# First graph layer of a two-layer graph network: (adj h) W0 in place of adj (h W0)

### What is the reference?

```python
h = relu(layernorm(x))                         # x: 256 nodes x 512, no affine
adj[src, dst] = 1; adj = adj + eye             # 4096 edges, set, not added
d = rsqrt(adj.sum(axis=1))
x = x + d[:, None] * adj * d[None, :] @ (h @ W0) + bias0
h = relu(layernorm(x))
# second layer: Chebyshev network of 5 terms
xn = layernorm(h) * gamma + beta
A[dst, src] += edge_weight                     # weighted adjacency
P = -dinv[:, None] * A * dinv[None, :]         # dinv from A's degrees
T0, T1 = xn, P @ xn;  Tk = 2 * P @ T(k-1) - T(k-2)
out = sum_k Tk @ cheb_W[k].T + cheb_b
x = x + xn @ lin_W.T + lin_b + leaky_relu(out, 0.01)
```

### What was edited?

The first layer takes the product in the other order. The scaled h, split into `h_hi` and `h_lo`, is the stationary operand and adj the moving one, so that (adj h) comes out transposed in `t_ps`, and it is then multiplied by W0 into `sup_ps`. The first layer's transposes of h are gone. Counting runs in one piece, and weighted chunks stand around the degrees and the aggregation (8), behind it (1), ahead of the second layer's turn (9), behind that (2), behind the first products with the first Chebyshev weight (2, chunks 20 and 21), and later (10). The cast copies `src_r` start in groups of four and no longer wait for W0, and the loads of the other weights wait for them. The lines left out below rename semaphores and tiles (`sup_hi`, `sup_lo` become `h_hi`, `h_lo`).

```diff
@@ -37,9 +37,9 @@
 K = 5
 EPS = 1e-5
 QUAD = 4
-SRC_GROUPS = [(0, 8), (8, 8), (16, 4), (20, 4), (24, 4), (28, 4)]
+SRC_GROUPS = [(0, 4), (4, 4), (8, 8), (16, 4), (20, 4), (24, 4), (28, 4)]
 SRC_RING = 16
-LOW_BY_ACT = [0, 1, 2, 3, 8, 9, 10, 11, 12, 13]
+LOW_BY_ACT = [0, 1, 2, 3, 8, 16, 17, 18, 19]
 
 
...
@@ -206,10 +206,10 @@
             w0_rows = w0.rearrange("(c p) f -> p c f", p=P)
             sp.dma_start(raw[:, 0, 0:PC], w0_rows[:, 0:PC]).then_inc(in_w0_first, 16)
             sp.dma_start(raw[:, 0, PC:DC], w0_rows[:, PC:DC]).then_inc(in_w[0], 16)
-            sp.wait_ge(in_w0_first, 16)
-            sp.wait_ge(in_w[0], 16)
             sp.dma_start(row_bias[:, 0:1], rows[:, 0:1]).then_inc(in_bias0, 16)
             sp.dma_start(col_gb[:], cols).then_inc(in_cols, 16)
+            for g in range(3):
+                sp.wait_ge(srcs[g], 16)
             for s in range(1, NW):
                 if s >= RAW:
                     sp.wait_ge(wlo_made, PIECE * (s - RAW + 1))
@@ -247,10 +247,11 @@
                 pool.dma_start(w_hi[W_SLOT[s]][:],
                                wt[s - 1].rearrange("(c p) f -> p c f", p=P)).then_inc(w_cast[s], 16)
 
-            pool.wait_ge(in_w0_first, 16)
-            pool.wait_ge(in_w[0], 16)
             src_group(0)
             src_group(1)
+            src_group(2)
+            pool.wait_ge(ew_hi_made, 1)
+            nc.gpsimd.tensor_tensor(ew_lo[:], ew[:], ew_hi[:].bitcast(F32), ALU.subtract).then_inc(ew_ready, 1)
 
             pool.wait_ge(half_made, 1)
...
             nc.gpsimd.tensor_tensor(dn[:], deg0[:], half_neg[:], ALU.pow).then_inc(dn_made, 1)
 
+            src_group(3)
             cast_high(1)
-            src_group(2)
+            src_group(4)
             pool.wait_ge(ve_made, 2)
             nc.gpsimd.tensor_tensor(rs[:, 1], ve[:, 1], half_neg[:], ALU.pow).then_inc(rs_made, 1)
 
-            for g in range(3, len(SRC_GROUPS)):
+            for g in range(5, len(SRC_GROUPS)):
                 src_group(g)
 
@@ -297,7 +299,7 @@
             def wdst(part, chunks):
 
                 scale, made = ((ew_hi[:].bitcast(F32), wdst_hi), (ew_lo[:], wdst_lo_act))[part]
-                act.wait_ge(ew_ready, 1)
+                act.wait_ge((ew_hi_made, ew_ready)[part], 1)
                 for c in chunks:
                     act.wait_ge(onehots, c + 1)
                     nc.scalar.activation(wdst_r[:, c, part], onehot[:, c // QUAD, 1, c % QUAD], ACT.Copy,
@@ -310,33 +312,31 @@
                 nc.scalar.activation(scratch[:], x_sb[:, h], ACT.Copy, scale=-1.0 / D,
                                      accum_out=x_nmean[:, h:h + 1]).then_inc(mean_made, 1)
                 act.wait_ge(mean_made, h + 1)
-                nc.scalar.activation(u[:, h], x_sb[:, h], ACT.Relu, bias=x_nmean[:, h:h + 1]).then_inc(u_made, 1)
-            high_of_w0(0)
-            for i in range(2):
-                act.wait_ge(turned, NH)
-                nc.scalar.activation(t_hi[:, 2 * i:2 * i + 2], t_ps[i][:].rearrange("p (c n) -> p c n", c=2),
-                                     ACT.Copy).then_inc(thi_made, 1)
-            high_of_w0(1)
-            for h in range(NH):
+                nc.scalar.activation(u[:, h], x_sb[:, h], ACT.Relu, bias=x_nmean[:, h:h + 1])
                 nc.scalar.activation(scratch[:], x_sb[:, h], ACT.Square, bias=x_nmean[:, h:h + 1],
                                      accum_out=x_sq[:, h:h + 1]).then_inc(sq_made, 1)
                 act.wait_ge(sq_made, h + 1)
+            act.wait_ge(in_ew, 16)
+            nc.scalar.activation(ew_hi[:], ew[:], ACT.Copy).then_inc(ew_hi_made, 1)
             wdst(0, range(4))
-            wdst(1, range(2))
+            wdst(1, range(4))
+            high_of_w0(0)
+            wdst(0, range(4, 8))
             act.wait_ge(deg_done, 1)
             nc.scalar.activation(deg0[:], deg_ps[:, 0:2 * NH].rearrange("p (h t) -> p h t", t=2)[:, :, 0],
                                  ACT.Copy).then_inc(deg_copied, 1)
-            wdst(1, range(2, 4))
-            wdst(0, range(4, 8))
+            wdst(0, range(8, 9))
+            wdst(1, range(8, 9))
             for h in range(NH):
                 act.wait_ge(sscale_made, 1)
-                act.wait_ge(sup_done, h + 1)
-                nc.scalar.activation(sup_hi[:, h], sup_ps[h][:], ACT.Copy,
-                                     scale=sup_scale[:, h:h + 1]).then_inc(suphi_made, 1)
-            for c in (8, 9):
-                wdst(0, range(c, c + 1))
-                wdst(1, range(c, c + 1))
-            wdst(0, range(10, 11))
+                nc.scalar.activation(h_hi[:, h], u[:, h], ACT.Copy,
+                                     scale=sup_scale[:, h:h + 1]).then_inc(hhi_made, 1)
+            high_of_w0(1)
+            for i in range(2):
+                act.wait_ge(aggt_done, i + 1)
+                nc.scalar.activation(t_hi[:, 2 * i:2 * i + 2], t_ps[i][:].rearrange("p (c n) -> p c n", c=2),
+                                     ACT.Copy).then_inc(thi_made, 1)
+            wdst(0, range(9, 18))
 
             act.wait_ge(mean1_made, 1)
             nc.scalar.activation(u[:, 0], x1[:, 0], ACT.Relu, bias=x1_nmean[:, 0:1]).then_inc(u1_made_act, 1)
@@ -346,14 +346,14 @@
                     act.wait_ge(sq1_made, h)
                 nc.scalar.activation(scratch[:], x1[:, h], ACT.Square, bias=x1_nmean[:, h:h + 1],
                                      accum_out=x1_sq[:, h:h + 1]).then_inc(sq1_made, 1)
-            wdst(1, range(10, 11))
-            for c in (11, 12, 13):
+            wdst(1, range(16, 18))
+            for c in (18, 19):
+                wdst(0, range(c, c + 1))
                 wdst(1, range(c, c + 1))
-                wdst(0, range(c, c + 1))
+            wdst(0, range(20, 21))
 
             act.wait_ge(in_cols, 16)
             act.wait_ge(xturned, NH)
-            act.wait_ge(sup_done, NH)
             for dest, made in ((t_hi, xhi_made_act), (t32, t32_made)):
                 for c in range(DC // 2):
                     nc.scalar.activation(dest[:, c], t_ps[c // 2][:, (c % 2) * N:(c % 2 + 1) * N], ACT.Identity,
@@ -365,11 +365,11 @@
                     act.wait_ge(y_done, NH * i + h + 1)
                     nc.scalar.activation(b32[k][:, h], z_ps[k][h][:], ACT.Copy).then_inc(b32_made, 1)
 
-            wdst(0, range(14, 18))
+            wdst(0, range(21, 24))
             high(2)
-            wdst(0, range(18, 22))
+            wdst(0, range(24, 27))
             b_copy(0, 4)
-            wdst(0, range(22, 32))
+            wdst(0, range(27, 32))
             high(3)
             for h in range(NH):
                 act.wait_ge(aw_done, h + 1)
@@ -452,55 +452,55 @@
 
             for c in range(2 * QUAD):
                 onehot_chunk(c)
-
-            dve.wait_ge(in_ew, 16)
-            nc.vector.tensor_copy(ew_hi[:], ew[:]).then_inc(ew_hi_made, 1)
-            onehot_quad(2)
-            dve.wait_ge(ew_hi_made, 1)
-            nc.vector.tensor_tensor(ew_lo[:], ew[:], ew_hi[:].bitcast(F32), ALU.subtract).then_inc(ew_ready, 1)
-            for g in range(3, EC // QUAD):
+            for g in range(2, EC // QUAD):
                 onehot_quad(g)
             dve.wait_ge(sq_made, NH)
             nc.vector.tensor_scalar(ve[:, 0], x_sq[:], 1.0 / D, EPS, ALU.mult, ALU.add).then_inc(ve_made, 1)
-            t_low(0)
-            add_bias(0)
             dve.wait_ge(eye_made, 1)
             for q in range(NH):
                 dve.wait_ge(counted, 1)
                 nc.vector.scalar_tensor_tensor(out=adj[:, q], in0=count_ps[q][:, 0:N], scalar=1.0,
                                                in1=eye[:, P - q * P:P - q * P + N], op0=ALU.min,
                                                op1=ALU.add).then_inc(adj_made, 1)
-            t_low(1)
+            wdst_low(4, 4)
             low(0, 0)
-            low(0, 1)
             dve.wait_ge(rs_made, 1)
             dve.wait_ge(dn_made, 1)
             nc.vector.tensor_tensor(sup_scale[:], dn[:], rs[:, 0], ALU.mult).then_inc(sscale_made, 1)
-            wdst_low(4, 4)
-            for h in range(NH):
-                dve.wait_ge(suphi_made, h + 1)
-                nc.vector.scalar_tensor_tensor(out=sup_lo[:, h], in0=sup_ps[h][:], scalar=sup_scale[:, h:h + 1],
-                                               in1=sup_hi[:, h].bitcast(F32), op0=ALU.mult,
-                                               op1=ALU.subtract).then_inc(suplo_made, 1)
+            add_bias(0)
+            for h in range(NH):
+                dve.wait_ge(hhi_made, h + 1)
+                nc.vector.scalar_tensor_tensor(out=h_lo[:, h], in0=u[:, h], scalar=sup_scale[:, h:h + 1],
+                                               in1=h_hi[:, h].bitcast(F32), op0=ALU.mult,
+                                               op1=ALU.subtract).then_inc(hlo_made, 1)
+            low(0, 1)
+            t_low(0)
             add_bias(1)
-
-
-            dve.wait_ge(dn_made, 1)
-            for h in range(NH):
-                dve.wait_ge(agg_done, h + 1)
```

(102 more changed lines are left out.)

### Where does the old version spend its time?

The page is one execution under the profiler, slowest core; times in us unless marked ns, Lnnn a source line. Parts: engine busy times, 40 slices in busy tenths (PEclk is TensorE's granted clock), DMA queues, the critical chain, the costliest instruction groups (busy, mean ns, idle before and its releaser), DMA issues.

```text
span 84.7 us, 1182 instructions
## 1 busy us (share of the span) xinstructions
PE 81.1 (96%) x398; PEld 65.3 (77%) x398; DVE 65.9 (78%) x113; ACT 48.1 (57%) x92; POOL 9.7 (11%) x20
## 2 busy tenths in 40 slices
PE   5999999999999999999999999999999999999970
PEld 3679877784887788888888888888788888888960
DVE  3799998997995899999999057690587598796670
ACT  6194999778799799999900190740545220220400
POOL 6100333440026202000000030000000000000000
PEclk9999999999999999999999999999999999999999
DMA  0885189999999972999600860003910000000033
GB/s 15 255 263 228 19 165 334 397 402 398 393 389 421 426 261 87 225 376 313 249 5 7 250 239 0 0 0 77 374 44 8 0 0 0 0 0 0 0 124 124
DMA packets 6805, 14.54 MB, mean 172 GB/s; under 512 B 784, under 2 KB 1040, under 8 KB 6800
## 3 DMA queue, kind: packets, MB, share of 16 engines
q1 hardware_dynamic: 5152, 9.23, 34.9%
q0 software_dynamic: 1648, 5.24, 17.8%
HBM read 9.75 MB, written 0.52 MB: 121 GB/s over the span
## 4 chain that ended last, share of the span: by engine, by line
PE 96%; DVE 1%; issue 0%
PE bank L708 30%; PE bank L749 17%; PE bank L827 13%; PE bank L797 11%; PE bank L660 10%; PE bank L815 3%; PE bank L672 3%; PE bank L763 3%; PE bank L678 2%; PE bank L733 2%; PE bank L724 1%; DVE res L654 1%; PE bank L837 0%; DVE warm L397 0%
## 5 line engine op out<-in xcount | busy, mean ns | idle before, releaser
L440 DVE TENSOR_TENSOR w_lo<-raw,w_hi 128x1024 fp32r<-128x1024 f32 x14 | 16.4, 1218 | 0.0
L749 PE MATMUL bank<-wdst_r,src_r 128*128 128x512 f32 x64 | 15.4, 392 | 0.0
L303 ACT ACTIVATE wdst_r<-onehot,ew_hi 128x256 fp32r<-128x256 bf16 x32 | 13.9, 500 | 0.0
L749 PEld LDWEIGHTS bank<-wdst_r,src_r 128*128 128x128 f32 x64 | 11.9, 188 | 2.5
L708 PE MATMUL bank<-w_hi,t_hi 128*128 128x512 f32 x52 | 13.5, 397 | 0.0
L708 PE MATMUL bank<-w_hi,t_lo 128*128 128x512 f32 x52 | 13.2, 394 | 0.0
L708 PEld LDWEIGHTS bank<-w_hi,t_lo 128*128 128x128 f32 x52 | 9.7, 188 | 2.2
L708 PEld LDWEIGHTS bank<-w_hi,t_hi 128*128 128x128 f32 x52 | 9.5, 188 | 2.2 <-issue 0.3
L295 ACT ACTIVATE w_hi<-raw 128x1024 fp32r<-128x1024 f32 x10 | 10.0, 1052 | 1.2 <-DMA raw<-wt 1.2
L797 PE MATMUL bank<-w_lo,t_hi 128*128 128x512 f32 x40 | 10.0, 391 | 0.0
L411 DVE TENSOR_TENSOR onehot<-iota,ed 128x512 bf16<-128x512 bf16 (+1 forms) x14 | 9.8, 762 | 0.0
(11 more groups left out here) (114 smaller groups left out, 109.9 us busy)
## 6 DMA issues: line engine op xcount, KB each, us to landing
raw<-wt SPq DMA_DIRECT2D x6, 1024.0 KB, 6.2
src_r<-onehot POOLq DMA_DIRECT2D x2, 1024.0 KB, 10.1
src_r<-onehot POOLq DMA_DIRECT2D x4, 512.0 KB, 5.2
raw<-w SPq DMA_DIRECT2D x2, 512.0 KB, 5.8
w_hi<-wt POOLq DMA_DIRECT2D x1, 1024.0 KB, 10.4
x_sb<-x SPq DMA_DIRECT2D x2, 256.0 KB, 2.9
row_bias<-rows SPq DMA_DIRECT2D x1, 512.0 KB, 12.2
row_bias<-rows SPq DMA_DIRECT2D x1, 256.0 KB, 2.7
```

Of the source, the lines that this page charges most:

```text
L303: nc.scalar.activation(wdst_r[:, c, part], onehot[:, c // QUAD, 1, c % QUAD], ACT.Copy, scale=scale[:, c:c + 1]).then_inc(made, 1)
L440: nc.vector.tensor_tensor(w_lo[slot][:, part], raw[:, s % RAW, part], w_hi[slot][:, part].bitcast(F32), ALU.subtract).then_inc(wlo_made, 1)
L749: mm = nc.tensor.matmul(aw_ps[m][:], src_r[:, c % SRC_RING, m * P:(m + 1) * P], wdst_r[:, c].rearrange("p t n -> p (t n)"), start=c == 0, ...
```

### How fast was the old version?

| what | value |
|---|---|
| median of 3 runs | 86.47 us (86.43 to 86.53) |
| profiled execution | 86.51 us |
| its span | 84.7 us |
| TensorE matmul (PE) busy | 81.1 us, 96% of the span |
| VectorE (DVE) busy | 65.9 us, 78% |
| ScalarE (ACT) busy | 48.1 us, 57% |
| GpSimd (POOL) busy | 9.7 us, 11% |

### What happened to the run time?

Change in run time: +12.7%.

The changed kernel took 97.42 us (median of 4 runs, 97.20 to 97.97) against 86.50 us for the kernel before: a ratio of 1.127, with a 95% interval of 1.123 to 1.132. It is 10.9 us slower. The span of the profiled execution went from 84.7 to 95.6 us.

A forecast was written before the change was run, and what follows sets the result against it. It took TensorE, almost without gaps, to set the end. The kernel before, the front, the wait for chunk 20 and the slower clock summed as 86.5 + 0 + 6.1 + 1.5 = 94.1 us; it predicted 94.0 us, between 91.9 and 95.6.

The forecast's parts named there:

- The wait for chunk 20: Behind the first products with the second weight, TensorE waits about 6.1 us for VectorE's low halves of chunks 20 and 21.
- The clock in the gap: While TensorE waits for chunk 20 the clock may fall; some 3 us of work at half speed adds about 1.5 us.
- The front comes out even: Before the second layer's weighted chunks 20 and 21, gains and waits were taken to cancel, entering the sum as 0.
- gained by the transposes: In the first layer, taking eight transposes out of TensorE's stream saves about 1 us.
- waiting in the counting: Counting, now with nothing between, waits about 1 us for VectorE's one-hot rows.
- around the second normalisation: TensorE loses about 0.5 us more in waits around the second normalisation.

### Why the prediction had the direction right and missed the range

It said 94.0 us, between 91.9 and 95.6; the kernel took 97.42 us against 86.50 us before. The main cause of the outcome is the one that it named. TensorE reaches weighted chunks 20 and 21 right behind the first products with the first Chebyshev weight, while VectorE makes their low halves only behind four `w_lo` operations of 4.62 us in all. With nothing else changed but these low halves made ahead of the second layer's t_hi, the kernel took 88.72 us: 8.7 of the 10.9 us.

- **The wait for chunk 20, forecast at 6.1 us, cost 6.9 us.** The mechanism held; the size was short. It is the 8.70 us of that run less the clock's 1.79 us, and TensorE's timeline shows idle time of 6.65 us there. Of the 0.55 us between the forecast and the timeline, 0.14 us passed from the end of the low halves, at 42.90 us, to TensorE's start, which the forecast left out. The other 0.4 us is VectorE's: it began its work behind the transposes 0.75 us after TensorE had gone on to the next chunks, before 0.34 us. What caused this isn't settled. The delay was 0.34 us with the two low halves made there, but also 0.33 us in one run with the low halves still late and only the subtraction moved.

- **The clock in the gap, forecast at 1.5 us, cost 1.79 us.** With 60 products of a zero tile put into the gap, so that TensorE stayed busy while the wait itself stayed, the kernel took 95.63 us, and the twelve products behind the gap took 2.98 us. Without them the granted clock was 0.50, 1.2 GHz, as TensorE began again, and the twelve took 4.71 us; before the change they took 2.78 us. The Trainium skill, in TensorE: Matmul & The Clock Gate, section What's actually happening, says that the array runs at half rate after idling and comes back to full rate by being busy. The trace agrees: 0.50, then 0.69 over the next stretch, then 1.00. The forecast took the clock from the first twelve counting matmuls, 2.56 us against 2.69 us for 24 later ones. They ran from 3.79 to 6.36 us, and the clock record in the trace of before begins only at 6.63 us, with 1.00 (the page's full clock ahead of that is no record); so their low clock is read from their length alone. They show a slow start, and not that a gap in mid-kernel slows the clock; that was a guess, and it held.

- **"The front comes out even" is the step that failed, and the range with it.** It cost 10.92 - 8.70 = 2.2 us, where the sum had 0; without it the time would have been 86.50 + 8.70 = 95.2 us, within the range. Of this, 1.14 us is the subtraction of `ew_hi` from the edge weights, which the change moves from VectorE to GpSimd. The forecast gave it no term, though the diff has it. On GpSimd it lasted 3.62 us, until 12.59 us, while VectorE made one-hot rows until 12.48 us without a break. ScalarE waited 2.08 us for it, then the degrees, the scale and the aggregation came late. With the subtraction put back on VectorE (0.18 us) the kernel took 96.22 us; with that and the earlier low halves together, 87.58 us. The Trainium skill, in SBUF — State Buffer, section Who interferes with whom, says that a VectorE instruction with two inputs in SBUF contends with a GpSimd instruction that reads SBUF. The trace agrees with that as far as it goes: the one-hot operation has two such inputs, and the GpSimd operation ended 0.11 us after the last of them. That this is why it took 3.62 us is not shown, as no run made the subtraction on GpSimd with VectorE idle.

- **The rest of the front is 1.08 us, about 0.5 us of which stood in the forecast's own terms.** It had about 1 us gained by the transposes against about 1 us of waiting in the counting and 0.5 us around the second normalisation. That is a loss of 0.5 us and not even, and the sum left it out. With both the early low halves and the subtraction on VectorE, counting lost 1.55 us to VectorE's pace, and 0.66 us was spent waiting for the low halves of chunks 14 and 15. The removed transposes had been worth 1.08 us in TensorE's stream. These three come to 1.13 us; they are read from that trace, and no run took them apart. The new order of the products was not shown to cost anything by itself.

The parts are differences of medians, so they add to the whole by construction: 6.91 + 1.79 + 1.14 + 1.08 = 10.92 us. The last one compares runs of two sets; against the kernel before in its own set, 86.58 us, it is 1.00 us.

### What carries over to other kernels?

When work is pulled forward on a saturated engine, follow each of its operands through the order of the engine that makes it, chunk by chunk: here a chunk number that moved from 14 to 20 in one stream met an operation left in its old place in another, and a 0.68 us operation cost 8.7 us. Charge a gap on TensorE with the clock as well as with its length: here 1.79 us on top of 6.65 us. And cost even the smallest operation that a diff moves to another engine, beside what its neighbours do at that moment: 32 columns took 0.18 us on one engine and 3.62 us on the other.

### What did the runs show of the hardware that wasn't expected?

A GpSimd operation on 128 x 32 elements lasted 3.62 us while VectorE ran its one-hot operations back to back. Four other small GpSimd operations of the same run, powers of 128 x 2 elements made while VectorE was idle, lasted 0.70 to 0.72 us. The longer one began amid VectorE's operations of 1.2 us and ended 0.11 us after the last of them. In the two other runs that kept it on GpSimd it lasted 3.62 and 3.59 us and again ended 0.11 to 0.12 us after that. A small GpSimd operation isn't always held up so: the power of the degrees, beside VectorE's operations with two inputs in SBUF, lasted 1.34 us before the change and 0.74 us with the subtraction back on VectorE.

A gap of 6.65 us cost 1.79 us more than its length: the granted clock was 0.50 as TensorE began again, 0.69 over the stretch from 45.08 to 47.74 us, and then 1.00. 60 products of a zero tile whose result nobody reads took 6.57 us in that gap and made the kernel 1.8% faster.
